# Layer 1's bias vectors computed as rows, two on two column tiles, and turned to columns through memory

**Profiler page.** One profiled execution on the slowest core, in us unless ns is written; L12 is line 12 of the kernel. 1 busy time (PEld: TensorE's weight loads), 2 busy tenths in 40 slices (PEclk: granted clock), 3 DMA queues, 4 the chain that ended last, 5 costly groups with the idle time before them and its releaser, 6 DMA issues.

```text
span 3294.1 us, 49300 instructions
## 1 busy us (share of the span) xinstructions
PE 3258.4 (99%) x20152; PEld 2544.0 (77%) x20152; DVE 1888.5 (57%) x2744; ACT 1342.8 (41%) x2275; POOL 587.3 (18%) x651
## 2 busy tenths in 40 slices
PE   9999999999999999999999999999999999999989
PEld 7777887778877788777887778777787778877767
DVE  4567446664566735666356753666536674466643
ACT  3555225552255423554235531455224562245521
POOL 0224002230022300323002320024101340012300
PEclk8999999999999999999999999999999999999999
DMA  8213112221222302223022230222202212121010
GB/s 295 87 56 112 43 68 73 63 100 39 82 66 71 108 18 96 54 72 116 10 93 71 57 111 17 90 68 58 109 27 93 65 52 106 46 77 40 27 51 33
DMA packets 87998, 240.62 MB, mean 73 GB/s; under 512 B 26976, under 2 KB 37472, under 8 KB 77664
## 3 DMA queue, kind: packets, MB, share of 16 engines
q1 hardware_dynamic: 87776, 237.46, 21.9%
HBM read 205.68 MB, written 29.66 MB: 71 GB/s over the span
## 4 chain that ended last, share of the span: by engine, by line
PE 93%; issue 3%; DVE 2%; ACT 1%; DMA 1%; POOL 0%; POOLq 0%; SPq 0%; DVEq 0%
PE ops L615 22%; PE tps L703 15%; PE ops L717 14%; PE sps L659 14%; PE sps L691 12%; PE sps L615 8%; PE tps L615 3%; PE sps L629 2%; PE sps L756 1%; DVE pt L1206 1%; PE tps L601 1%; DMA wv_place<-wv_split 1%; PE sps L763 1%; ACT p_even L947 0%; ACT pr L939 0%
## 5 line engine op out<-in xcount | busy, mean ns | idle before, releaser
L1190 DVE TENSOR_REDUCE nmax<-sps 128x1 f32<-128x1024 f32 x512 | 603.1, 1220 | 381.4 <-PE sps L691 371.9
L939 ACT ACTIVATE pr<-sps,nmax 128x1024 f32<-128x1024 f32 x576 | 639.0, 1118 | 341.6 <-DVE nmax L1400 298.5
L703 PEld LDWEIGHTS tps<-idn,pr 128*128 128x128 f32 x4608 | 515.4, 141 | 153.6 <-issue 114.6
L703 PE MATMUL tps<-idn,pr 128*128 128x128 f32 x4608 | 613.1, 276 | 13.9 <-ACT p_even L947 8.2
L1472 POOL TENSOR_TENSOR ob<-osum,rb 64x256 fp32r<-64x256 f32 x240 | 205.5, 856 | 2320.9 <-ACT osum L963 2311.9
L691 PE MATMUL sps<-kq 64*128 64x512 f32 x3072 | 425.2, 408 | 0.0
L691 PEld LDWEIGHTS sps<-kq 64*128 64x128 f32 x3072 | 270.1, 184 | 134.4 <-issue 89.9
L615 PE MATMUL sps<-kq,xn 128*128 128x512 f32 x1536 | 363.0, 393 | 0.0
L615 PEld LDWEIGHTS sps<-kq,xn 128*128 128x128 f32 x1536 | 284.8, 188 | 57.5
L615 PE MATMUL ops<-xn,wqk 128*128 128x512 f32 x1152 | 296.2, 401 | 0.0
L615 PE MATMUL ops<-pt,v 128*128 128x256 f32 (+1 forms) x1536 | 271.3, 337 | 0.0
(11 more groups left out here) (139 smaller groups left out, 3609.9 us busy)
## 6 DMA issues: line engine op xcount, KB each, us to landing
rb<-inverse_sums SPq DMA_DIRECT2D x144, 256.0 KB, 3.7
pt<-m_split SPq DMA_DIRECT2D x16, 2048.0 KB, 7.8
wqk<-wqk_split SPq DMA_DIRECT2D x31, 1024.0 KB, 5.1
y<-in_x SPq DMA_DIRECT2D x8, 2048.0 KB, 7.9
out_x<-y SPq DMA_DIRECT2D x64, 256.0 KB, 2.1
wp<-wp_split SPq DMA_DIRECT2D x30, 512.0 KB, 4.6
trow<-in_x SPq DMA_DIRECT2D x28, 512.0 KB, 4.0
xa<-in_x SPq DMA_DIRECT2D x7, 2048.0 KB, 7.9
```

What stands on the lines that cost most here:

```text
L703: last = nc.tensor.transpose(tps[h][:, j * P:(j + 1) * P], pr[:, i % 2, (4 * h + j) * P:(4 * h + j + 1) * P], idn[:])
L939: nc.scalar.activation(pr[:, i % 2, :], sps[unit[0]][:], ACT.Exp, bias=nmax[:, i % 4:i % 4 + 1], accum_out=rsum[:, i // GRP % 2, col:col + ...
L1190: op.tensor_reduce(out=nmax[:, i % 4:i % 4 + 1], in_=src[:], axis=AX.X, op=ALU.max, negate=True).then_inc(maxed, 1)
```

**Starting point.**

| | before |
|---|---|
| time, median of 3 runs | 3296.14 us (3295.95 to 3297.5) |
| the profiled execution's own time | 3296.34 us |
| span of the profiled execution | 3294.1 us |
| mean granted TensorE clock | 0.994 |
| TensorE matmuls busy | 3258.4 us (99%) |
| VectorE busy | 1888.5 us (57%) |
| ScalarE busy | 1342.8 us (41%) |
| GpSimd busy | 587.3 us (18%) |
| share of TensorE in the chain that ended last | 93% |

**Task.**

```python
# layer 0
x_norm = group_norm(x, gamma, beta)
qkv = einsum('bchw,oc->bohw', x_norm, w_qkv) + b_qkv
attn = softmax(einsum('bhcn,bhcm->bhnm', q, k) * hd ** (-0.5))
out = einsum('bhnm,bhcm->bhcn', attn, v)
x = x + einsum('bchw,oc->bohw', out, w_proj) + b_proj
# layer 1
hn = group_norm(x, gn_gamma, gn_beta)
q = conv1x1(hn, q_w, q_b); k = conv1x1(hn, k_w, k_b); v = conv1x1(hn, v_w, v_b)
attn = softmax(einsum('bci,bcj->bij', q, k) * c ** (-0.5))
out = einsum('bcj,bij->bci', v, attn)
x = x + conv1x1(out, proj_w, proj_b)
```

**Change tried.** The bias vector becomes the stationary operand (one column) and the weight moves, 512 columns at a time, so that a product is 4 matmuls and comes out as a row. Two products go to output partitions 0 and 64 of one bank, alternating. ScalarE copies the rows to the tile `trow`, four stores put them into memory, and one load brings all of them back as columns (`vcol`), from which VectorE makes the terms in `der` later than before. The products of the value biases of both layers are now made together, behind the third of the four value units. The sum over the bias products is reduced on VectorE first, so that it is one matmul. In `two_halves` a unit's bank is taken when its first matmul is due, the order of the first projection's matmuls is changed, and VectorE interleaves M1's low parts with the first normalisation.

```diff
         R_D = dram("inverse_sums", [2, P, GRP])
+        ROW_D = dram("bias_rows", [4, C])
...
         bb = sb("bb", [P, KT])
+        bbs = sb("bbs", [P, 1])
+        vcol = sb("vcol", [P, 4, KT])
         t0 = sb("t0", [P, 1])
...
         p_one = sem("p_one")
+        p_row = sem("p_row")
+        row_out = sem("row_out")
+        vcol_in = sem("vcol_in")
...
+        def row_of(i):
+
+            return trow[i % 2 * HD:i % 2 * HD + 1, i // 2 * HALF:(i // 2 + 1) * HALF]
+
         def part_of(n, l, k):
...
             load(wp1_raw, wp1, WP1)
+            def rows_out(i):
+
+                sp.wait_ge(p_row, i + 2)
+                for e in range(2):
+                    sp.dma_start(ROW_D[i + e:i + e + 1, :], row_of(i + e)).then_inc(row_out, 16)
+
             sp.wait_ge(wv_in, 16)
             store_whole(WV0, WV_D, w_out)
+            rows_out(0)
             sp.wait_ge(qk_out[WQ0], QK_OUT)
...
                 sp.dma_start(WP_D[p].rearrange("p (l n) -> p l n", l=2), src[:, :, p, :]).then_inc(w_out, 16)
+            rows_out(2)
+            sp.wait_ge(row_out, 16 * 4)
+            sp.dma_start(vcol[:], ROW_D.rearrange("v (k p) -> p v k", p=P),
+                         allow_slow_non_contiguous=True).then_inc(vcol_in, 16)
             sp.wait_ge(w_lo[M2], KT)
...
-            def by_vector(dst, w, col):
-                for c in range(KT):
-                    for k in range(KT):
-                        ins = mm(dst[:, c:c + 1], w[:, k, c * P:(c + 1) * P], vec[:, col, k:k + 1],
-                                 start=k == 0, stop=k == KT - 1)
-                return ins
+            def by_vectors(bank, *terms):
+
+                for k in range(KT):
+                    for e, (col, w) in enumerate(terms):
+                        last = mm(bank[e * HD:e * HD + 1, :], vec[:, col, k:k + 1], w[:, k, :],
+                                  start=k == 0, stop=k == KT - 1)
+                last.then_inc(p_mm, 1)
...
-                dsts = [s_take(unit) for unit in units]
+                dsts = [sps[unit[0]] for unit in units]
                 for n, k, arrival in order:
+                    if k == 0:
+                        s_take(units[n])
                     if arrival is not None:
...
-            def v_units(units, w):
-
-                for m in range(0, MT, 2):
-                    two_halves([units[m // 2]], lambda n, h, k, a: xn[:, a, k, (m + h) * P:(m + h + 1) * P],
+            def v_units(units, w, first=0):
+
+                for n, unit in enumerate(units, first):
+                    m = 2 * n
+                    two_halves([unit], lambda n, h, k, a: xn[:, a, k, (m + h) * P:(m + h + 1) * P],
                                lambda h, k, l: w[:, l, k, :], [(0, k, None) for k in range(KT)])
...
             gn_matmul(0, 0, 1)
-            pe.wait_ge(p_vec, 2)
+            pe.wait_ge(p_vec, 3)
             pe.wait_ge(p_one, 1)
-            by_vector(tps[0][:, 0:KT], wq1_raw, BK1)
-            by_vector(tps[0][:, KT:2 * KT], wk1_raw, BQ1)
-            for k in range(KT):
-                last = mm(tps[0][:, 2 * KT:2 * KT + 1], ones[:], bb[:, k:k + 1], start=k == 0, stop=k == KT - 1)
-            last.then_inc(p_mm, 1)
+            mm(tps[1][:, 0:1], ones[:], bbs[:], start=True, stop=True).then_inc(p_mm, 1)
+            by_vectors(tps[0], (BK1, wq1_raw), (BQ1, wk1_raw))
             pe.wait_ge(wqk_in, 32)
             channel_units([pro_unit(0), pro_unit(1)], wqk, (P, 0),
-                          [(n, k, k + 1 if n == 0 else None) for k in range(KT) for n in range(2)])
-            pe.wait_ge(w_in[WP0], 16)
-            by_vector(tps[1][:, 0:KT], raw[WP0], BV0).then_inc(p_mm, 1)
+                          [(0, 0, 1), (0, 1, 2), (1, 0, None), (1, 1, None),
+                           (0, 2, 3), (1, 2, None), (0, 3, 4), (1, 3, None)])
             pe.wait_ge(wv_in, 16)
-            v_units([pro_unit(2 + n) for n in range(MT // 2)], wbig[0])
-            pe.wait_ge(w_in[WP1], 16)
-            pe.wait_ge(p_vec, 6)
-            by_vector(tps[0][:, 0:KT], wp1_raw, BV1).then_inc(p_mm, 1)
+            v_units([pro_unit(2 + n) for n in range(3)], wbig[0])
+            for n in (WP0, WP1):
+                pe.wait_ge(w_in[n], 16)
+            pe.wait_ge(p_vec, 5)
+            by_vectors(tps[1], (BV0, raw[WP0]), (BV1, wp1_raw))
+            v_units([pro_unit(2 + n) for n in range(3, MT // 2)], wbig[0], 3)
             scores0(0, 0)
-            pe.wait_ge(p_vec, 8)
+            pe.wait_ge(p_row, 4)
             for i in range(2):
...
+            def rows(i, bank, done):
+
+                act.wait_ge(p_mm, done)
+                for e in range(2):
+                    nc.scalar.activation(row_of(i + e), bank[e * HD:e * HD + 1, :], ACT.Identity, bias=0.0).then_inc(p_row, 1)
+
             weight_hi(WQ0)
...
             weight_hi(WV0)
+            rows(0, tps[0], KT + 2)
             qk_hi(pro_unit(0), k_of[0][0], BK0)
...
                 next_v_out(pro_unit(2 + n), n)
+            rows(2, tps[1], KT + 3)
             for u in range(2):
...
             op.tensor_scalar(vec[:, BQ0, :], vec[:, BQ0, :], SCALE0, None, ALU.mult).then_inc(p_vec, 1)
+            dve.wait_ge(p_vec, 1)
+            op.tensor_reduce(out=bbs[:], in_=bb[:], axis=AX.X, op=ALU.add).then_inc(p_vec, 1)
...
-                dve.wait_ge(p_mm, KT + 1)
-                op.tensor_scalar(der[:, KB1, :], tps[0][:, 0:KT], SCALE1, None, ALU.mult).then_inc(p_vec, 1)
-                op.tensor_scalar(der[:, TWC, :], tps[0][:, KT:2 * KT], SCALE1, None, ALU.mult).then_inc(p_vec, 1)
-                op.tensor_scalar(t0[:], tps[0][:, 2 * KT:2 * KT + 1], SCALE1, None, ALU.mult).then_inc(p_vec, 1)
-                op.tensor_copy(ones_r[:], ones[:]).then_inc(p_vec, 1)
+                dve.wait_ge(vcol_in, 16)
+                op.tensor_scalar(der[:, KB1, :], vcol[:, 0, :], SCALE1, None, ALU.mult).then_inc(p_vec, 1)
+                op.tensor_scalar(der[:, TWC, :], vcol[:, 1, :], SCALE1, None, ALU.mult).then_inc(p_vec, 1)
+                op.tensor_tensor(der[:, BO0, :], vcol[:, 2, :], vec[:, BP0, :], ALU.add).then_inc(p_vec, 1)
+                op.tensor_tensor(der[:, BO1, :], vcol[:, 3, :], vec[:, BP1, :], ALU.add).then_inc(p_vec, 1)
+                dve.wait_ge(p_vec, 9)
...
                 lo_part(M1, k, m1_dst[k], s_free[k // 2] if k % 2 == 1 else w_lo[M1])
-            for k in range(0, KT, 2):
-                gn_apply_pair(0, 0, xin, k)
+                if k % 2 == 1:
+                    gn_apply_pair(0, 0, xin, k - 1)
             weight_lo(WV0)
-            bias_terms()
+            dve.wait_ge(p_mm, KT + 1)
+            op.tensor_scalar(t0[:], tps[1][:, 0:1], SCALE1, None, ALU.mult).then_inc(p_vec, 1)
+            op.tensor_copy(ones_r[:], ones[:]).then_inc(p_vec, 1)
             qk_lo(pro_unit(0), 0, k_of[0], BK0)
             qk_lo(pro_unit(1), 1, q_of[0], BQ0)
-            dve.wait_ge(p_mm, KT + 2)
-            op.tensor_tensor(der[:, BO0, :], tps[1][:, 0:KT], vec[:, BP0, :], ALU.add).then_inc(p_vec, 1)
             weight_lo(WP0)
...
             dve.wait_ge(w_lo[WP0], KT)
+            dve.wait_ge(p_mm, KT + 3)
             weight_lo(WP1)
-            dve.wait_ge(p_mm, KT + 3)
-            op.tensor_tensor(der[:, BO1, :], tps[0][:, 0:KT], vec[:, BP1, :], ALU.add).then_inc(p_vec, 1)
             row_max(att(0, 0), 0, 0)
...
                 lo_part(M2, k, m2_dst[k], w_lo[M2])
+            bias_terms()
             for b in range(B):
```

**Outcome.** Run time stayed within half a per cent, down by 0.33%.

| | before | after |
|---|---|---|
| time, median | 3296.14 us (3295.7 to 3297.82, 7 runs) | 3285.06 us (3284.05 to 3285.99, 7 runs) |
| ratio after to before | | 0.9967, 95% interval 0.9957 to 0.9977 |
| profiled execution: its own time, span | 3296.34 us, 3294.1 us | 3284.87 us, 3282.6 us |
| mean granted clock | 0.994 | 0.997 |

The kernel is 11.1 us faster. 3284 us was forecast, with 3279 to 3291. TensorE was busy for 3240.5 us instead of 3258.4.

The account below looks back on a forecast made before the run. TensorE was taken to bound the kernel's start, so time removed there shortens the end. 7.4 us (projection), 3.4 (second lot), minus 1.2 (third lot) and 2 (clock) made about 12 us: 3284 us, range 3279 to 3291.

Parts of the forecast that it names:

- projection ends earlier: First projection at the kernel's start: ends at 41 us instead of 48.4, 7.4 us won.
- second lot gone, an eviction bared: Old second lot of 32 one-column records, 4.38 us: goes, but had hidden a bank's eviction; 3.4 us won.
- value units at a better clock: Value units: with wider work instead of one-column matmuls, another 2 us won.
- last lot as rows, an eviction bared: Third old lot, 3.47 us: replaced by 3.7, about 1 us of eviction bared; 1.2 us lost.
- What bounds the start: Kernel start: TensorE bounds it from 4 us on, unless another engine arrives last; the projection then waits for normalised input.
- A lot of rows, two products on two column tiles, costs 3.7 us: Each new lot of 16 records, 512 moving columns: two column tiles overlap, so about 3.7 us.
- The projection's term: First projection: 48 records at 0.252 us, 12.1 us from 28.5 to 41; first normalised chunk a us earlier.
- The clock: Granted clock stood at 0.5 between 30 and 34 us while one-column matmuls ran; wider work wins 2 us in value units.
- The gather in front of VectorE: Row stores and column gather leave after 69 us, needed about 83 when VectorE starts on attention: just in time.
- strongest way to the other side: Gather takes some 25 us, holds VectorE until about 97, sets it back 16: 3300 us; chance of slower 0.05.

**Why the prediction was right, and where a size was off.**

The forecast was 3284 us, and 3285.06 was measured. The main cause of the 11.1 us is that TensorE's bias products and the sum by ones, all on the path at the start, shrank from 21.1 to 7.4 us. 6.4 us of that came back as idle time, and a higher granted clock gave 3.7 us (1.9 in the value units, 1.5 in the first scores and M2, 0.3 in the projection). The largest piece is the form of the two value-bias products: with these two alone as one-column matmuls again, at the change's place, the kernel took 3293.8 us, 8.7 more than the changed kernel (5.5 us for the lot, 2.7 for the value unit behind it, at a lower clock).

Term by term, from the two traces (an eviction is the copy of a finished bank by ScalarE or VectorE; it is bared where TensorE has to wait for it, because the lot that filled that time is gone):

| step of the prediction | forecast | measured |
|---|---|---|
| projection ends earlier (first lot as rows, then bound by the normalised input) | 7.4 us | 5.6 (48.36 to 42.71) |
| second lot gone, an eviction bared | 3.4 | 3.0 (4.38 to 1.35) |
| value units at a better clock | 2 | 1.9 (24.22 to 22.28) |
| last lot as rows, an eviction bared | -1.2 | -1.3 (3.47 to 3.53 + 1.2) |
| first scores and M2 at a better clock | left out | 1.5 (14.24 to 12.77) |
| sum to the end of M2 | 12 (11.6) | 10.8 |

- **What bounds the start: right.** TensorE was the path: its order ran without a wait from lot to lot. With the change's schedule put on the old kernel alone, nothing moved (3295.8 us beside 3295.3). In the changed kernel the wait for the normalised input takes over up to 29.2 us, as the prediction had it.
- **A lot of rows, two products on two column tiles, costs 3.7 us: right (3.6).** The 3.6 us hold for alternating tiles. With one product after the other the lot took 5.3 us, and not the 7.3 us that 16 records cost at the prediction's 0.455 us each: as I read the trace, the tiles overlap in part there too.
- **The projection's term was mis-sized.** The prediction put its 48 records at 12.1 us from 28.5 us on. They started at 29.2, since the interleaving brought the first normalised chunk 0.4 us earlier (29.1 instead of 29.4) and not 1 us. They took 13.5 us, because the clock stood at 0.50 from about 27.4 to 34 us, from within 3.9 us in which TensorE had nothing to do. The prediction saw this gap, but its pace of 0.252 us a record came from value units that ran at 0.50 for only a part of their time. With the gap filled by computing the first lot twice, the projection took 11.15 us and the kernel 3283.1 us.
- **The clock: the direction was right, the place only half.** The prediction blamed one-column matmuls and counted 2 us in the value units. That held (1.9), and the clock does fall during one-column matmuls with TensorE busy: with the value-bias products left as columns behind the third value unit it went from 1.00 to 0.50 during their 64 records. It left out that the scores and M2 behind the last lot gain in the same way, 1.5 us (the clock there was 0.68 from 80 to 84 us in the kernel before), and this nearly paid for the miss of 1.8 us in the projection. So part of the closeness of the total is two errors against each other.
- **The second lot (layer 0's value-bias product, right behind the projection) is gone: right in size, but one condition was not seen.** The saved time was counted as free. With only the first two products as rows, and the next product still right behind the projection, TensorE waited 7.5 us for that product's weight, which lands at about 47.3 us, and the kernel took 3298.0 us: nothing won. With the two value-bias products still as columns, but moved behind three value units, the kernel had no such wait and took 3293.8 us. So the first lot's gain hangs on the change moving the product that reads this weight.
- **The gather in front of VectorE: harmless, not "just in time".** The load that turns the rows to columns, 2,048 single words, landed in 2.9 us, 8.7 us before its first use. The prediction's strongest way to the other side was that it takes some 25 us, holds VectorE until about 97 us and costs 16 us. No row of the kernel before showed such a time, and by the prediction's own 83 and 97 us the set-back would have been 14 us.

How the gain splits: the changed kernel with its first two products as columns again took 3288.9 us, 6.7 us less than before, some 1.3 of them from the sum by ones, which is one matmul there too. The first two products as rows brought the remaining 4 or so. Their lot is 8.0 us shorter (3.6 instead of 11.6), and 3.9 of that went into the wait for the normalised input.

The Trainium skill's page "TensorE: Matmul & The Clock Gate", Part 1, says that the clock is set by how busy the array has been recently: activity releases the throttle. The fall within the idle stretch of 3.9 us agrees with it. The profile's busy share does not tell what the clock will be, though: TensorE counted as busy for 4.00 of 4.00 us in the very stretch in which the one-column matmuls ran at 0.50.

**What to carry to other kernels.**

A product of a matrix with one vector is cheaper with the vector as the stationary operand: here 16 records of 512 moving columns on two column tiles took 3.6 us where 64 one-column records took 9 to 12, and the work behind them kept its clock. Before counting a shortened piece as gained, list what each of the next pieces waits for: here the normalised input took back 3.9 us, and a weight still on its way took all of the first lot's gain where its reader was not moved. A forecast of work behind a new idle stretch should be priced at the lower clock too.

**What the runs showed that I had not expected.**

- One-column matmuls brought the granted clock from 1.00 to 0.50 while TensorE was busy without a gap, and the value unit behind them took 8.4 us instead of 5.7.
- Computing the first two products a second time, 3.4 us of work in a gap, went with a piece behind it that was 2.35 us shorter (13.50 to 11.15 us).
- The idle stretch ahead of the projection did not always cost the clock: with 3.87, 4.07 and 4.08 us of idle it fell and the projection took 13.5, 13.9 and 13.6 us; with 3.53 us, in the kernel with only the first two products as rows, it stayed and the projection took 11.16. What decides between stretches so alike was not tried.
- A load of 2,048 single words came in 2.9 us on an otherwise quiet queue.
